# One-source comparisons in the message loop, and an end with one 128-row product

## The edit

In the loop the comparison takes one source array and one number per lane: the 516 source numbers are brought once a lap, as three runs of 172 with a gap behind each, and turned into six int16 copies, less 0, 128, ... 640; a comparison then holds all six against the first node number of its blocks. The nine steps take 6, 6, 6, 6, 6, 6, 6, 6 and 1 blocks. At the end the feature stage is gone: the turned features lie in lanes 64 to 127 of one tile, the turned sums are copied into lanes 0 to 63, and one product of 128 rows gives both. b3 times the degree is computed in the loop's first slots and added to each group's sums; the other biases are added where the product is read. The gate is a tangent, (1 + tanh(z/2))/2, per group; the factor 1/2 lies in ln2_g and ln2_b. Three of the five keep_busy calls are gone, and turning the update comes ahead of the next group's product.

```diff
-PICKS = [(0, 6), (6, 6), (12, 6), (18, 6), (24, 5), (29, 5), (34, 5), (39, 5), (44, 5)]
+PICKS = [(a, min(6, J - a)) for a in range(0, J, 6)]
 PICK_RING, PICK_BLOCKS, PICK_LAG = 3, 6, 5
+PICK_RUNS, PICK_RUN = 3, 172
+PICK_COLS = PICK_RUNS * PICK_RUN
+PICK_PAIR = 2 * PICK_COLS
...
-        pick = carve(slots_at, PICK_RING * PICK_BLOCKS * BE // 2).bitcast(BF16).rearrange("p (k a e) -> p k a e", k=PICK_RING, a=PICK_BLOCKS)
-        slots_at += PICK_RING * PICK_BLOCKS * BE // 2
-        pick_int = carve(slots_at, BE).bitcast(I32)
-        pick_src, pick_from = (carve(slots_at + BE + n * BE // 2, BE // 2).bitcast(I16) for n in range(2))
-        pick_no = stage[:, :, :, :].rearrange("p s t f -> p (s t f)")[:, 0:PICK_BLOCKS * BE // 2].bitcast(I16)\
-            .rearrange("p (a e) -> p a e", a=PICK_BLOCKS)
+        pick = carve(slots_at, PICK_RING * PICK_BLOCKS * PICK_COLS // 2).bitcast(BF16)\
+            .rearrange("p (k c) -> p k c", k=PICK_RING)
+        slots_at += PICK_RING * PICK_BLOCKS * PICK_COLS // 2
+        pick_int = carve(slots_at, PICK_RUNS * (PICK_RUN + 2)).bitcast(I32)\
+            .rearrange("p (r e) -> p r e", r=PICK_RUNS)[:, :, 0:PICK_RUN]
+        pick_src = stage[:, :, :, :].rearrange("p s t f -> p (s t f)")[:, 0:PICK_BLOCKS // 2 * (PICK_PAIR + 2) // 2].bitcast(I16)\
+            .rearrange("p (r e) -> p r e", r=PICK_BLOCKS // 2)[:, :, 0:PICK_PAIR]
         node_parts = ends[:, :, :].rearrange("p j f -> p (j f)")[:, 0:J * PARTS * D // 2].bitcast(BF16)\
             .rearrange("p (a q d) -> p a q d", a=J, q=PARTS)
-        aggT = carve(2 * J * ROW, 2 * AGG_COLS, D).rearrange("p (k c) -> p k c", k=2)
-        of_h, of_rows = (carve(n * J * ROW, J * ROW).rearrange("p (j f) -> p j f", j=J) for n in range(2))
-        hT = wide[0:D + 2, :, :].rearrange("p j f -> p (j f)")
+        of_rows = carve(0, J * ROW).rearrange("p (j f) -> p j f", j=J)
+        node_T = wide[:, :, :].rearrange("p j f -> p (j f)")
+        aggT, hT = node_T[0:D], node_T[D:2 * D]
...
             def load_pick(lap):
-                sp.dma_start(pick_int, src_row[:, bass.ds((LOOP * lap + PICKED) * BE, BE)].partition_broadcast(P)).then_inc(pick_loaded, DMA)
+                sp.dma_start(pick_int, src_row[:, bass.ds((LOOP * lap + PICKED) * BE, PICK_COLS)].partition_broadcast(P)
+                             .rearrange("p o (r e) -> p (o r) e", r=PICK_RUNS)).then_inc(pick_loaded, DMA)
...
-                sp.dma_start(hT, hT_d).then_inc(hT_loaded, DMA)
+                sp.dma_start(hT, hT_d[0:D, :]).then_inc(hT_loaded, DMA)
...
-            def h_product(q):
-
-                if q == 0:
-                    pe.wait_ge(hT_loaded, DMA)
-                if q >= 2:
-                    pe.wait_ge(h_kept, q - 1)
-                for j in range(4 * q, min(4 * q + 4, J)):
-                    n = j - 4 * q
-                    last = pe.matmul(ps[:, 2 * (q % 2) + n // 2, (n % 2) * ROW:(n % 2 + 1) * ROW], hT[:, j * P:(j + 1) * P], W("UGx"),
-                                     start=True, stop=True)
-                last.then_inc(h_multiplied, 1)
-
             def turn_agg(i, a, n):
 
                 if i >= 1:
                     pe.wait_ge(agg_copied, i)
-                else:
-                    pe.wait_ge(h_kept, KEEP_UNITS)
                 keep_busy(3, 8)
-                pe.wait_ge(rows_fetched[i], FETCHED + n * DMA)
+                pe.wait_ge(agg_ready, i + 1)
                 for t in range(n):
                     last = pe.transpose(ps[0:D, 3 + t // TB, (t % TB) * P:(t % TB + 1) * P], ybuf[:, a + t, :], ident[:, :])
                 last.then_inc(agg_turned, 1)
 
-            def agg_product(i, n):
+            def update_in(i, a, n):
 
                 if i >= 1:
                     pe.wait_ge(u_ready, i)
-                keep_busy(0, 2)
+                else:
+                    pe.wait_ge(update_ready, 1)
+                    pe.wait_ge(hT_loaded, DMA)
                 pe.wait_ge(agg_copied, i + 1)
                 for t in range(n):
-                    last = pe.matmul(ps[:, t // 2, (t % 2) * ROW:(t % 2 + 1) * ROW], aggT[:, i % 2, t * P:(t + 1) * P], W("UGa"),
+                    last = pe.matmul(ps[:, t // 2, (t % 2) * ROW:(t % 2 + 1) * ROW], node_T[:, (a + t) * P:(a + t + 1) * P], W("UG"),
                                      start=True, stop=True)
                 last.then_inc(agg_multiplied, 1)
 
@@ -1072,7 +1049,6 @@
 
                 if i >= 1:
                     pe.wait_ge(u_done, i)
-                keep_busy(5, 4)
                 pe.wait_ge(u_staged, i + 1)
                 for t in range(n):
                     last = pe.transpose(ps[:, 5 + t // TB, (t % TB) * P:(t % TB + 1) * P], stage[:, i % 2, t, :], ident[:, :])
@@ -1082,20 +1058,18 @@
 
                 if i >= 1:
                     pe.wait_ge(v_added, i)
-                keep_busy(7, 2)
                 pe.wait_ge(u_done, i + 1)
                 for t in range(n):
                     last = pe.matmul(ps[:, 7, t * D:(t + 1) * D], stageT[:, i % 2, t * P:(t + 1) * P], W("U2"), start=True, stop=True)
                 last.then_inc(v_done, 1)
 
             keep_busy(6, 32)
-            for q in range(KEEP_UNITS):
-                h_product(q)
             for i, (a, n) in enumerate(END_GROUPS):
                 turn_agg(i, a, n)
-                agg_product(i, n)
                 if i >= 1:
                     turn_update(i - 1, END_GROUPS[i - 1][1])
+                update_in(i, a, n)
+                if i >= 1:
...
-            def keep_h(q):
-
-                act.wait_ge(h_multiplied, q + 1)
-                n = min(4 * q + 4, J) - 4 * q
-                if n > 2:
-                    act.activation(of_h[:, 4 * q:4 * q + 4, :].rearrange("p (b t) f -> p b (t f)", b=2),
-                                   ps[:, 2 * (q % 2):2 * (q % 2) + 2, 0:2 * ROW], ACT.Copy).then_inc(h_kept, 1)
-                else:
-                    act.activation(of_h[:, 4 * q:4 * q + n, :].rearrange("p t f -> p (t f)"),
-                                   ps[:, 2 * (q % 2), 0:n * ROW], ACT.Copy).then_inc(h_kept, 1)
...
-            def gates(i0, i1):
-
-                act.wait_ge(u_ready, i1)
-                a, b = END_GROUPS[i0][0], sum(END_GROUPS[i1 - 1])
-                part = of_rows[:, a:b, HID:ROW]
-                act.activation(part, part, ACT.Sigmoid).then_inc(gate_done, 1)
-
-            def copy_agg(i, n):
+            def gate(i, a, n):
+
+                part = of_rows[:, a:a + n, HID:ROW]
+                act.activation(part, part, ACT.Tanh, scale=0.5).then_inc(gate_done, 1)
+
+            def copy_agg(i, a, n):
 
                 act.wait_ge(agg_turned, i + 1)
-                if i >= 2:
-                    act.wait_ge(agg_multiplied, i - 1)
-                act.activation(aggT[:, i % 2, 0:n * P], ps[0:D, 3:5, :].rearrange("p b c -> p (b c)")[:, 0:n * P], ACT.Copy)\
+                if i == 0:
+                    act.wait_ge(hT_loaded, DMA)
+                act.activation(aggT[:, a * P:(a + n) * P], ps[0:D, 3:5, :].rearrange("p b c -> p (b c)")[:, 0:n * P], ACT.Copy)\
...
-            for q in range(KEEP_UNITS):
-                keep_h(q)
             for i, (a, n) in enumerate(END_GROUPS):
-                copy_agg(i, n)
+                copy_agg(i, a, n)
                 if i >= 1:
                     hidden_update(i - 1, END_GROUPS[i - 1][1])
                 square_u(i, a, n)
+                gate(i, a, n)
                 roots(i, i, i - 2 if i >= 2 else None)
                 if i >= 1:
                     square_v(i - 1, *END_GROUPS[i - 1])
-                if i in GATES_AT:
-                    gates(*GATES_AT[i])
...
             def know_pick(lap):
 
                 dve.wait_ge(pick_loaded, DMA * lap)
-                dve.tensor_copy(pick_src, pick_int).then_inc(pick_known, 1)
+                dve.wait_ge(pick_ready, len(PICKS) * (lap - 1) + 1)
+                for a in range(PICK_BLOCKS):
+                    last = dve.tensor_scalar(pick_src[:, a // 2, (a % 2) * PICK_COLS:(a % 2 + 1) * PICK_COLS]
+                                             .rearrange("p (r e) -> p r e", r=PICK_RUNS), pick_int, float(-P * a), None, ALU.add)
+                last.then_inc(pick_known, 1)
+                dve.wait_ge(pick_known, lap)
 
             def mark_pick(lap, n):
 
                 first, blocks = PICKS[n]
-                dve.wait_ge(pick_known, (1 + len(PICKS)) * (lap - 1) + n + 1)
-                dve.wait_ge(pick_ready, len(PICKS) * (lap - 1) + n + 1)
-                dve.tensor_scalar(pick_from, pick_src, float(-P * first), None, ALU.add).then_inc(pick_known, 1)
-                dve.wait_ge(pick_known, (1 + len(PICKS)) * (lap - 1) + n + 2)
                 dve.wait_ge(pick_used, len(PICKS) * (lap - 1) + n + 1)
-                dve.tensor_tensor(pick[:, n % PICK_RING, 0:blocks, :], pick_from.unsqueeze(1).to_broadcast([P, blocks, BE]),
-                                  pick_no[:, 0:blocks, :], ALU.is_equal).then_inc(pick_ready, 1)
```

(75 more changed lines are left out.)

## The computation

```python
msg_input = jnp.concatenate([node_feats[src], edge_sh, edge_radial], axis=-1)   # 64 + 9 + 8
h = jax.nn.silu(msg_input @ W1 + b1)
h = jax.nn.silu(h @ W2 + b2)
messages = h @ W3 + b3
aggregated = jax.ops.segment_sum(messages, dst, num_segments=node_feats.shape[0])
update_input = jnp.concatenate([node_feats, aggregated], axis=-1)               # 64 + 64
gate = jax.nn.sigmoid(update_input @ G + gb)
u = jax.nn.silu(_layernorm(update_input @ U1 + ub1, ln1_g, ln1_b))
update = _layernorm(u @ U2 + ub2, ln2_g, ln2_b)
return node_feats + gate * update
```

## Baseline

| | |
|---|---|
| time, median of 3 | 4050.81 us |
| profiled execution: its time / its span | 4076.82 / 4075.1 us |
| TensorE matmul busy | 3013.5 us (74%) |
| VectorE busy | 1891.7 us (46%) |
| ScalarE busy | 1565.7 us (38%) |
| GpSimd busy | 1628.6 us (40%) |
| granted TensorE clock, mean | 0.839 |
| chain that ended last: TensorE / unknown queue / VectorE / issue / ScalarE | 53% / 26% / 9% / 7% / 4% |
| gathers of source rows, L663 | 1463, 1056 ns each |
| comparisons, L2130 | 225, 1610 ns each |

### Profiler output for the unedited kernel

How to read it: one execution, slowest core, us unless ns; L and a number is a source line. 1 busy time by engine, 2 the same in 40 slices (tenths; PEclk the granted TensorE clock), 3 DMA queues, 4 the chain that set the end, 5 groups by cost and what they waited for, 6 DMA issues and landing times.

```text
span 4075.1 us, 65736 instructions
## 1 busy us (share of the span) xinstructions
PE 3013.5 (74%) x21771; PEld 2327.4 (57%) x21771; DVE 1891.7 (46%) x2455; ACT 1565.7 (38%) x2617; POOL 1628.6 (40%) x1563
## 2 busy tenths in 40 slices
PE   3699997799963767767777677677767777677757
PEld 3477776798961555545555555455555555455545
DVE  5999998444541433333333333333333333333405
ACT  2688875232221333333333333233333333333415
POOL 3000000000016556655565566555565566566240
PEclk9999998899985778877777888777788788788857
DMA  2133333698971333323333333233333233233300
GB/s 101 80 158 142 158 150 150 264 369 322 361 238 32 93 84 86 86 80 82 83 89 83 84 91 84 76 83 83 86 86 86 82 89 86 78 93 85 87 21 16
DMA packets 204770, 477.12 MB, mean 117 GB/s; under 512 B 47655, under 2 KB 99033, under 8 KB 185708
## 3 DMA queue, kind: packets, MB, share of 16 engines
q1 hardware_dynamic: 153573, 422.33, 29.5%
q0 software_dynamic: 50144, 52.47, 6.4%
q10 hardware_dynamic: 1001, 1.66, 0.1%
HBM read 339.87 MB, written 136.41 MB: 117 GB/s over the span
## 4 chain that ended last, share of the span: by engine, by line
PE 53%; another core or an unknown queue 26%; DVE 9%; issue 7%; ACT 4%; DMA 1%; DVEq 0%; POOL 0%; ACTq 0%; POOLq 0%
PE ps L795 11%; PE ps L968 8%; PE ps L980 8%; PE ps L987 8%; PE ps L995 6%; PE ps L814 5%; PE ps L958 4%; DVE arena L1903 2%; DVE stageT L1879 1%; ACT ps L1351 1%; PE ps L1067 1%; ACT arena L1346 1%; ACT arena L1340 0%; PE ps L1044 0%
## 5 line engine op out<-in xcount | busy, mean ns | idle before, releaser
L663 POOL DMA_INDIRECT arena<-m_tab,m_idx x1463 | 1544.3, 1056 | 2213.3 <-issue 1575.1
L2150 DVE TENSOR_TENSOR_SCAN arena<-arena,ps 128x512 f32<-128x512 f32 x391 | 500.1, 1279 | 1311.3 <-ACT ps L1351 1025.9
L995 PEld LDWEIGHTS ps<-weights,arena 128*128 128x128 f32 x3128 | 472.8, 217 | 551.5 <-issue 544.0
L995 PE MATMUL ps<-weights,arena 128*128 128x64 f32 x3128 | 461.7, 294 | 304.0 <-issue 229.7
L1346 ACT ACTIVATE arena<-ps,weights 128x512 f32<-128x512 f32 x391 | 268.4, 686 | 862.7 <-remote 391.4
L958 PE MATMUL ps<-ident,arena 128*64 128x128 f32 x1564 | 267.2, 298 | 366.9 <-DVE arena L2137 225.8
L980 PE MATMUL ps<-arena,weights 81*128 81x512 f32 x782 | 480.6, 696 | 58.4 <-issue 34.7
L795 PE MATMUL ps<-arena 128*128 128x195 bf16 (+1 forms) x4802 | 481.6, 248 | 32.2 <-DVE arena L1845 31.6
L968 PE MATMUL ps<-ends,arena 128*128 128x192 bf16 x4900 | 464.9, 249 | 53.5 <-issue 51.5
L987 PE MATMUL ps<-arena,weights 128*128 128x512 f32 x782 | 469.5, 682 | 14.9 <-issue 13.6
L968 PEld LDWEIGHTS ps<-ends,arena 128*128 128x128 bf16 x4900 | 415.8, 99 | 71.6 <-issue 68.1
(11 more groups left out here) (277 smaller groups left out, 2369.9 us busy)
## 6 DMA issues: line engine op xcount, KB each, us to landing
arena<-count_d SPq DMA_DIRECT2D x98, 1568.0 KB, 8.5
arena<-keep_d SPq DMA_DIRECT2D x391, 256.0 KB
count_d<-arena SPq DMA_DIRECT2D x49, 1568.0 KB, 5.1
scan_rows<-arena SPq DMA_DIRECT2D x391, 128.0 KB
arena<-m_tab,m_idx POOLq DMA_INDIRECT x1463
arena<-attr_in SPq DMA_DIRECT2D x391, 34.0 KB
arena<-src_row SPq DMA_DIRECT2D x25, 256.0 KB
wide<-hT_d SPq DMA_DIRECT2D x1, 1617.0 KB
```

Source lines behind the costliest of these rows:

```text
L663: pool.indirect_dma_start(m_rows[:, k, t, :], None, m_tab, bass.IndirectOffsetOnAxis(ap=m_idx[:, k, t:t + 1].bitcast(U32), axis=0))\
L995: last = pe.matmul(m_back[k % BACK_RING][:, t * D:(t + 1) * D], m_scan[:, k % SCAN_RING, t * P:(t + 1) * P], W("W3"), start=True, stop=True)
L2150: dve.tensor_tensor_scan(m_scan[:, k % SCAN_RING, :], m_mask[:, k % MASK_RING, :], m_term[k % TERM_RING], before, ALU.mult, ALU.add).then_ ...
```

## Measured

Run time went up by 10.5%.

The changed kernel takes 4492.13 us (median of 10 runs, 4482.81 to 4501.46); the kernel before took 4073.98 us beside it (median of 10 runs, the three of the table among them). The ratio is 1.1045, with a 95% interval from 1.1013 to 1.1076: slower by a tenth. The profiled execution took 4486.68 us, its span is 4484.6 us, and the mean granted TensorE clock fell from 0.839 to 0.802.

What follows compares the result with a forecast made beforehand. The prediction took TensorE to set the pace in the message loop, with GpSimd ten slots ahead. From 4050.8 us it took 15 for the loop, 40 for the feature stage and 5 net for the gates: 3990 us, between 3915 and 4045.

Steps and rivals of the forecast that it cites:

- the one on the loop: Message loop: faster comparisons give GpSimd back perhaps 6 to 10 us a lap, mostly waiting time; about 15 us in 25 laps.
- That the comparison becomes faster: Loop's comparisons on VectorE: about 1 us for 3,096 numbers from one source, against 1.76 us plus a 0.27 us subtraction.
- The end: After the loop's last product: dropping the 80 us feature stage saves 40 us, half counted because an unnamed wait stays.
- the gates' term: End, nine groups: the gates' 1.28 us table load and fewer clock-keeping matmuls give perhaps 10 us.
- the added sum: End, nine groups: adding the sum of bias times degree takes about 5 us back.
- the unnamed wait would fall on the first groups: End: the feature stage's unnamed 21.57 us wait, beside the fetch of message sums, moves to the first groups.
- The other side: Head of each lap: preparation delays first scan 2 us, 50 in all; end gives 20: 4080 us; over 1% slower 0.07.

## Looking back

### Why the prediction was wrong

The prediction was 3990 us, between 3915 and 4045, with 0.07 for slower by over 1%. The kernel took 4492 us.

**The cause of the outcome.** In a run of gathers that GpSimd gives out every 1.25 us without a break, TensorE is held up after some 8 us: its matmuls start one or a few at a time, 0.7, 1.4 or 2.1 us apart, 20 matmuls in a stretch of 20 us, at a granted clock of 0.59, against 96 in 14 us as soon as GpSimd rests. VectorE and ScalarE are held up in such runs too. The old comparisons read two arrays, and each stretched a gather beside it from 0.94 to between 1.2 and 2.4 us; that loosened the runs, and TensorE did 214 matmuls in 26 us beside them. The new comparisons stretch nothing (947 ns a gather in place of 1056), the runs became unbroken, and a lap went from 101.1 to 119.0 us: about 11 us more of TensorE's waits, and 7 us more for the same matmuls, started singly and at a lower granted clock. Two runs show it as a cause. Cutting the old kernel's comparisons to 8 columns, less work and nothing else in the laps, took it to 4559 us, 1.086 of its time. Giving the changed kernel a memset of 1.2 us on GpSimd ahead of every four gathers, more work and nothing else, took it to 0.920 of the kernel before, TensorE's waits without a named cause from 518.0 to 1.6 us in 2,000, and all its waits from 657.4 to 443.5. And with the old comparisons put back, their load and preparation too, the changed kernel took 0.991 of the time before.

**The step that failed** is the one on the loop: that GpSimd gets back 6 to 10 us a lap, "in time that it mostly spends waiting", and that this is worth about 15 us in 25 laps. Its first half was right: the gathers are no longer stretched (56 a lap, 947 ns in place of 1056, make 6.1 us), and GpSimd does rest more, 14 to 19 us three times a lap. But the stretch was taken for a cost of GpSimd alone, which, being ahead, could have it for nothing. In fact the stretches were what kept the runs of gathers from holding the other engines up. The sign of the term was wrong, and it measured +438 us in place of -15.

The rows to see it in were in the trace of the kernel before. TensorE was said to set the pace, which was so, but a quarter of the chain was an unnamed queue (26%, and "issue" 7%; after the change 14% and 18%, so it is their sum that is to be watched), and in one and the same lap TensorE ran at 214 matmuls in 26 us while comparisons stretched the gathers and at 54 in 27 us when they had ended. Asking only what the faster comparisons free, and not what GpSimd does in the freed time to the others, missed it.

**That the comparison becomes faster** (about 1 us for 3,096 numbers, from 0.27 us for 512, which in plain proportion gives 1.6) did not come about either: with the gaps it took 1.80 us; without them, in a run of its own, 1.00 us, and then it stretched gathers to 1.50 us. In the two layouts tried, the speed and the peace for GpSimd exclude each other. The Trainium skill, in "SBUF — State Buffer", section "Who interferes with whom", says that a one-source VectorE instruction outside the two-port modes does not contend with GpSimd, that one in a two-port mode does, and that one with two SBUF inputs contends with GpSimd's reads. The three lengths of the gather beside them, 0.94, 1.50 and 2.05 us, agree, if the comparison of 1.80 us is taken for one outside the two-port modes and that of 1.00 us for one inside; the profile does not name the mode. The section also counts tensor_tensor among the operations that were seen not to stall a GpSimd DMA; here the two-source comparison did stretch the gather, and the measurement decides.

**The end**: 40 us were counted for the feature stage, half of its 80, and 5 for gates and clock-keeping matmuls less the added sum, 45 in all. It measured 29 us (199.3 to 170.4 from the loop's last product to the end of the span). Of the gates' term the profile shows 19 table loads of 1.28 us in place of 24. With the loop's comparisons put back and the changed end alone, the kernel took 0.991 of its time. That the unnamed wait would fall on the first groups was right: it is 47.45 us in the second group, beside the fetch of the sums, which is again an unbroken run of gathers. The measured gain is about a third below the forecast.

**The other side** that the prediction gave, the longer preparation at the head of each lap, was the wrong one: with one preparation in place of six, and one run in the load in place of three, the kernel still took 1.082 of the kernel before.

What stays open is by which path a run of gathers holds the other engines up. It is not that the DMA engines are full: their share in such a stretch was 0.10, at 23 GB/s. The Trainium skill, in "Runtime: NRT & Kernel Launch", section "Instruction fetch mechanics", says that a sequencer fetches its instructions through a DMA queue of its own and that this is mostly hidden. The profile lists two queues of the kind "instruction", with 29 and 21 packets in the whole execution, and neither moved a packet between 1600 and 3600 us, before or after. So the record gives this path no support, and no other was tried. How long a break must be was not tried either: a break of 2.0 us after every four gathers (1.2 of them the memset) and the longer ones of the wait for rows both sufficed, and the old comparisons' stretches, 0.3 to 1.5 us more on a gather, only while they lasted.

### What to carry to other kernels

Before taking a contention away, ask what the relieved engine will do with the time, and whom its free run slows: look in the trace of the kernel before for a stretch in which the contention happens to be absent, and compare the rates there. Where TensorE's matmuls of one straight stretch start singly, with "issue" between them and at regular distances, look at what GpSimd's DMA queue does at that time, and try a short break in it; here a useless memset of 1.2 us per four gathers was worth 8% against the kernel before. An engine that is ahead by ten slots need not run at its full rate.

### What the runs showed of the hardware that was not expected

- Beside 20 indirect gathers in a row, 1.25 us apart, TensorE went on at full rate for about 8 us (2942.72 to 2950.9) and then started its matmuls one or a few at a time, 0.7, 1.4 or 2.1 us apart, until 3.5 us after the last gather; the DMA engines' share was 0.10 meanwhile. With a break after every four gathers it did not happen in 2,000 us (1.6 us of unnamed waits).
- VectorE and ScalarE were held up beside such runs as well. In the kernel before, a reduction on VectorE whose input had been ready since 1640.22 us began at 1661.04, 3.6 us after the last gather of a run; in the kernel after, a copy on ScalarE began 15 us after its input was ready. No packet of an instruction queue moved in the loop from 1600 to 3600 us.
- The rows of a slot's gathers land late: where they ended GpSimd's wait, in the run that made it wait for them, it had waited 2.2 to 4.1 us behind the slot's last gather (2900 to 3010 us).
- One comparison of 3,096 int16 numbers to bf16 took 1.80 us with its source in three runs with gaps, and 1.00 us with the source in one piece; only the latter stretched gathers.
- The kernel before took 4073.98 us when the change was measured and 4198.14 and 4202.90 us on the two chips of the experiments, 3% more, so times of different measurements are compared here by ratios alone. Whether the chip makes the difference is not shown.
